# A decoder layer on one core: reordered engine programs, interleaved value and FFN products, and key blocks placed by DMA

## The diff under test

Each engine's `body` is put in a new order, with other lags: TensorE's pipeline is one step shorter (4 for 5), those of ScalarE, VectorE and GpSimd one longer (6 for 5). Attend products are issued singly, those of the two token halves in turn, and down products between them; gate and up products are issued by halves. The keys are copied once, and eight DMAs place them in `k_blk`, which is zeroed at the start. The exponents are worked out from the scan's result directly: VectorE makes two, GpSimd a third (`rwkv_decay`) and the limit of one (`rwkv_limit`). The hidden integers keep their offset in f16, and a ninth product for each half takes it out.

```diff
# SyncE
+            def place_keys(b, p, m):
+                wait(sp, kts_ready, b + 1)
+                wait(sp, st_ready, 5 * b - 5)
+                for h in range(HG):
+                    sp.dma_start(k_blk[p][h * DH:(h + 1) * DH, :, h * S:(h + 1) * S],
+                                 k_t[p][h * DH:(h + 1) * DH, :, :]).then_inc(k_placed[p], 16)
...
-                if s[3]: place_values(*s[3])
-                if s[0]: load_x(*s[0])
-                if s[6]: store(*s[6])
-                if s[1]: load_context(*s[1])
+                if s[8]: load_x(*s[8])
+                if s[11]: place_values(*s[11])
+                if s[10]: place_keys(*s[10])
+                if s[9]: load_context(*s[9])
+                if s[14]: store(*s[14])
# GpSimd
+            def rwkv_decay(b):
+                pool.wait_ge(pp_ready, b + 1)
+                wait(pool, e_ready[1], b)
+                pool.tensor_tensor(out=d_old[:, :, :], in0=pp[:, :, 0:T], in1=pp[:, :, 1:1 + T], op=ALU.subtract
+                                   ).then_inc(d_ready[1], 1)
+            def rwkv_limit(b):
+                pool.wait_ge(cur_exp_ready, b + 1)
+                wait(pool, e_ready[2], b)
+                pool.tensor_scalar(d_lim[:, :, :], d_cur[:, :, :], E_MAX, NEG_INF, ALU.min, ALU.max).then_inc(d_ready[2], 1)
...
+                if s[6]: ln_scale(2, s[6][0])
+                if s[1]: rwkv_limit(s[1][0])
+                if s[1]: rwkv_decay(s[1][0])
                 if s[4]: ln_scale(1, s[4][0])
                 if s[2]: ln_scale(0, s[2][0])
                 if s[1]: rwkv_den(s[1][0])
                 if s[0]: rwkv_dx(*s[0])
...
# ScalarE
-            def keys_blocked(b, p):
...
-                for h in range(HG):
-                    last = sc.activation(k_blk[p][:, :, h * S:(h + 1) * S],
-                                         pr[:, 0:G * S].rearrange("p (g s) -> p g s", g=G), ACT.Copy,
-                                         scale=head_mask[:, h:h + 1])
+            def keys_copied(b, p, m):
...
+                sc.activation(flat(k_t[p][:, :, :]), pr[:, 0:G * S], ACT.Copy).then_inc(kts_ready, 1)
...
-                sc.activation(flat(hq_t[:, j, :, :]), (pt, pu)[j][:, :].bitcast(f16), ACT.Identity,
-                              bias=magic_n[:, 0:1]).then_inc(hqts_ready, 1)
+                sc.activation(flat(hq_t[:, j, :, :]).bitcast(f32), (pt, pu)[j][:, :], ACT.Copy).then_inc(hqts_ready, 1)
# TensorE
-                for n in range(INNER // P):
-                    last = mm(pg[:, 0:C], hq_t[:, j, n, :], wd_q[:, n, :], start=n == 0, stop=n == INNER // P - 1)
+                mm(pg[:, 0:C], hq_t[:, j, part, :], wd_q[:, part, :], start=part == 0, stop=False)
+                if part == INNER // P - 1:
+                    mm(pg[:, 0:C], neg_half[:, :], wd_part[:, :], start=False, stop=True).then_inc(down_ready, 1)
...
+                if s[4]: down(s[4][0], 0, 0)
+                if s[3]: attend(s[3][0], s[3][1], s[3][2], 0, 2, 0)
+                if s[3]: attend(s[3][0], s[3][1], s[3][2], 1, 2, 0)
+                if s[3]: attend(s[3][0], s[3][1], s[3][2], 0, 2, 1)
+                if s[4]: down(s[4][0], 0, 1)
+                if s[3]: attend(s[3][0], s[3][1], s[3][2], 0, 3, 0)
+                if s[4]: down(s[4][0], 0, 2)
...
+                if s[3]: attention_transpose(s[3][0])
+                if s[4]: hidden_transpose(s[4][0], 1)
+                if s[2]: keys_transpose(s[2][0])
+                if s[4]: down(s[4][0], 0, 6)
+                if s[4]: down(s[4][0], 0, 7)
+                if s[3]: attention_out(s[3][0], 0)
+                if s[3]: attention_out(s[3][0], 1)
+                if s[1]: rwkv_out(s[1][0], 0)
+                if s[1]: rwkv_out(s[1][0], 1)
+                if s[0]: rwkv_in(s[0][0], 1, 0)
...
+                if s[4]: down(s[4][0], 1, 4)
+                if s[2]: score(s[2][0], s[2][1], s[2][2], 0)
...
+            schedule(pe, body, 4, warm)
# VectorE
-                v.tensor_tensor(out=z[:, :, :], in0=pk[:, :].rearrange("p (g t) -> p g t", g=G), in1=pp[:, :, 0:T],
-                                op=ALU.subtract).then_inc(z_ready, 1)
...
-                for g in range(G):
-                    last = v.tensor_scalar(dst[:, g, :], z[:, g, :], vec[:, c, g:g + 1], lim, ALU.add, op)
+                    v.tensor_tensor(out=d_new[:, :, :], in0=pk[:, :].rearrange("p (g t) -> p g t", g=G),
+                                    in1=pp[:, :, 1:1 + T], op=ALU.subtract).then_inc(d_ready[0], 1)
...
+                        last = v.scalar_tensor_tensor(out=d_cur[:, g, :], in0=pk[:, g * T:(g + 1) * T],
+                                                      scalar=vec[:, 4, g:g + 1], in1=pp[:, g, 0:T],
+                                                      op0=ALU.add, op1=ALU.subtract)
...
```

More of the change, by code:

```diff
@@ L146, in build @@
         kr = sb("kr", [S, C])
+        k_t = [sb(f"k_t{i}", [P, G, S]) for i in range(2)]
         k_blk = [sb(f"k_blk{i}", [P, G, FLATP]) for i in range(2)]
@@ L251, in build @@
         kt_ready = sem("kt_ready")
-        kblk_ready = sem("kblk_ready")
+        kts_ready = sem("kts_ready")
+        k_placed = [sem(f"k_placed{i}") for i in range(2)]
         x1t_ready = sem("x1t_ready")
@@ L677, in weight @@
             def weight(b, n):
-                dst, src, scale = ((e_new, d_new, 1.0), (e_old, d_old, -1.0), (e_cur, d_cur, 1.0), (e_r, rneg, 1.0))[n]
+                dst, src = ((e_new, d_new), (e_old, d_old), (e_cur, d_lim), (e_r, rneg))[n]
                 act.wait_ge(d_ready[n], b + 1)
                 wait(act, rw_ready, b)
-                sc.activation(dst[:, :, :], src[:, :, :], ACT.Exp, scale=scale).then_inc(e_ready[n], 1)
+                if n == 1:
+                    for g in range(G):
+                        last = sc.activation(dst[:, g, :], src[:, g, :], ACT.Exp, bias=wneg[:, g:g + 1])
+                    last.then_inc(e_ready[n], 1)
+                else:
+                    sc.activation(dst[:, :, :], src[:, :, :], ACT.Exp).then_inc(e_ready[n], 1)
             def reciprocal(b):
@@ L745, in body @@
             def body(s):
+                if s[3]: q_transposed(s[3][0], s[3][1])
+                if s[2]: weight(s[2][0], 3)
+                if s[2]: reciprocal(s[2][0])
+                if s[5]: hidden_scaled(s[5][0], 1)
+                if s[4]: attention_transposed(s[4][0])
+                if s[3]: keys_copied(*s[3])
+                if s[6]: ffn_apply(*s[6])
+                if s[1]: weight(s[1][0], 0)
+                if s[5]: hidden_integers(s[5][0], 1)
+                if s[1]: weight(s[1][0], 1)
+                if s[1]: weight(s[1][0], 2)
+                if s[4]: apply_attention(s[4][0], s[4][1])
+                tables("silu_and_others")
                 if s[2]: apply_rwkv(s[2][0], s[2][1])
@@ L845, in rwkv_in @@
                     if n == 1:
-                        wait(pe, kblk_ready, b - 1)
+                        wait(pe, kts_ready, b - 1)
                     if n == 2:
@@ L867, in queries @@
                     pe.wait_ge(x1ts_ready, b + 1)
-                    wait(pe, z_ready, b + 2 if b_next(b) else 0)
+                    wait(pe, d_ready[0], b + 2 if b_next(b) else 0)
+                    wait(pe, cur_exp_ready, b + 2 if b_next(b) else 0)
                 project(pk, x1_t, XQ, q_ready, j)
@@ L889, in keys_transpose, with score @@
                 last.then_inc(kt_ready, 1)
-            def score(b, p, n):
+            def score(b, p, m, n):
                 j, g, part = n // 4, n // 2 % 2, n % 2
@@ L936, in shifted_middle, with attend @@
                 last.then_inc(st_ready, 1)
-            def attend(b, p, m, j, q):
-                if q == 0:
+            def attend(b, p, m, j, q, s):
+                if q == 0 and s == 0:
                     pe.wait_ge(pt_ready, 5 * b + 5)
                     pe.wait_ge(v_placed[p], 16 * len(V_PIECES) * m + 16 * len(V_PIECES))
[L943 to L948, removed]
+                g, n = PAIRS[q][s]
+                k, c0 = ROWS[n], (g * HG + HEAD0[n]) * VW
+                last = mm(pb[j][:, c0:c0 + NHEAD[n] * VW], p_t[0:k, q, s, j * P:(j + 1) * P],
+                          v_blk[p][0:k, g, n, 0:NHEAD[n] * VW], start=q == 0 and s == 0,
+                          stop=q == 4 and s == 1, skip_group_check=True)
+                if q == 4 and s == 1:
                     last.then_inc(o_ready, 1)
@@ L968, in x2_transpose, with gate_product, up_product, ffn_product @@
                 last.then_inc(xqt_ready, 1)
-            def gate_product(b, u):
-                if u == 0:
+            def gate_product(b, u, g):
+                if u == 0 and g == 0:
                     if isinstance(b, int) and b == 0:
-                        pe.wait_ge(dve_setup, 5)
+                        pe.wait_ge(dve_setup, 6)
                     pe.wait_ge(xqts_ready, b + 1)
                     wait(pe, raw_ready[2], 2 * b)
[L976 to L980, removed]
+                if g == 0:
```

(95 more changed lines are left out.)

210 lines of the change are left out of this document (91 added, 119 removed).

## The program it belongs to

```python
def wkv(time_decay, u, k, v):            # linear recurrence over T, per channel
    w = -jnp.exp(time_decay)
    ...
    # pp' = max(pp + w, k); e1b = exp(pp + w - pp'); e2b = exp(k - pp')
    # aa' = e1b*aa + e2b*v; bb' = e1b*bb + e2b
    # y = (e1*aa + e2*v) / (e1*bb + e2), e1, e2 with u + k in place of k
...
rwkv = jax.nn.sigmoid(r) * wkv(time_decay, time_first, k, v)
x = _layernorm(x + rwkv @ Wo.T)

# cross attention on 77 context rows, 16 heads of 16; RMS norm and rope on q and k
attn = jax.nn.softmax(jnp.einsum('bhtd,bhsd->bhts', q, k) * scale, axis=-1)
x = _layernorm(x + jnp.einsum('bhts,bhsd->bhtd', attn, v).reshape(B, T, C) @ Wo.T)

# FFN, inner size 1024: inputs rounded to 127 steps a row, weights to -1, 0, 1 times a mean
gate = jax.nn.silu(_bitlinear(x, w_gate)); up = _bitlinear(x, w_up)
x = _layernorm(x + _bitlinear(gate * up, w_down))
```

## Baseline

| what | value |
|---|---|
| time, median of 3 runs | 1153.58 us (1147.87 to 1153.74) |
| span of the profiled execution | 1147.4 us; the run nearest to it took 1147.87 us |
| mean granted TensorE clock | 0.961 of full |
| TensorE busy | 1010.2 us, 88% |
| VectorE busy | 961.8 us, 84% |
| ScalarE busy | 890.4 us, 78% |
| GpSimd busy | 632.7 us, 55% |
| DMA | 36.90 MB, q1 11.6% of 16 engines |

### Its profile

How to read it: one execution, slowest core, us unless ns; L and a number is a source line. 1 busy time by engine, 2 the same in 40 slices (tenths; PEclk the granted TensorE clock), 3 DMA queues, 4 the chain that set the end, 5 groups by cost and what they waited for, 6 DMA issues and landing times. The chain is left out here.

```text
span 1147.4 us, 21276 instructions
## 1 busy us (share of the span) xinstructions
PE 1010.2 (88%) x6434; PEld 749.6 (65%) x6466; DVE 961.8 (84%) x2345; ACT 890.4 (78%) x1654; POOL 632.7 (55%) x1145
## 2 busy tenths in 40 slices
PE   2548899999999999999999999999999999998774
PEld 2336676777776676677776676677776676676551
DVE  2785899998999999999999999998899999895543
ACT  4265788888888888888888888888888888886755
POOL 4364655555566655655565665555566665654300
PEclk7788999999999999999999999999999999998986
DMA  6001101111011111111001111111001111100000
GB/s 228 19 4 24 25 25 33 33 35 34 8 30 34 34 33 33 33 34 34 15 23 35 34 33 33 34 34 35 17 21 34 35 33 33 33 17 12 13 10 18
DMA packets 83109, 36.90 MB, mean 32 GB/s; under 512 B 54837, under 2 KB 82485, under 8 KB 82997
## 3 DMA queue, kind: packets, MB, share of 16 engines
q1 hardware_dynamic: 82997, 35.56, 11.6%
HBM read 24.62 MB, written 8.39 MB: 29 GB/s over the span
## 5 line engine op out<-in xcount | busy, mean ns | idle before, releaser
L500 POOL TENSOR_TENSOR veps<-mv,ln_eps 128x2 f32<-128x2 f32 x96 | 18.9, 197 | 266.1 <-DVE mv L1115 266.1
L945 PEld LDWEIGHTS pb<-v_blk,p_t 128*128 128x128 f32 (+1 forms) x1280 | 149.4, 193 | 9.7 <-ACT p_t L704 9.7
L945 PE MATMUL pb<-v_blk,p_t 128*128 128x51 f32 (+2 forms) x1280 | 152.7, 276 | 2.1 <-ACT p_t L704 2.1
L675 ACT ACTIVATE gate_silu<-pg,gate_scale 128x512 f32<-128x512 f32 x128 | 88.0, 687 | 57.4 <-PE pg L989 55.9
L704 ACT ACTIVATE p_t<-pb 128x512 f32<-128x512 f32 x160 | 90.8, 589 | 43.8 <-PE pb L925 25.4
L1300 DVE TENSOR_REDUCE m_pad<-pb 128x4 bf16<-128x308 f32 x256 | 114.3, 469 | 10.4 <-PE pb L900 10.3
L1237 DVE TENSOR_TENSOR hid<-gate_silu,pu 128x512 f32<-128x512 f32 x128 | 87.7, 685 | 24.6 <-PE pu L989 20.5
L615 ACT ACT_TABLE_LOAD x74 | 94.9, 1283 | 1.3
L1123 DVE SCALAR_TENSOR_TENSOR mix<-dx,vec,x_t 128x256 f32<-128x256 f32 x192 | 86.1, 508 | 5.7 <-POOL dx L557 5.7
L564 POOL TENSOR_TENSOR den_cur<-e_cur,bb 128x512 f32<-128x512 f32 x32 | 37.8, 1182 | 94.1 <-DVE bb L1179 94.0
L850 PE MATMUL pk<-mix,w_sb 128*128 128x256 f32 x256 | 71.8, 407 | 17.0 <-DVE mix L1123 8.8
(11 more groups left out here) (180 smaller groups left out, 2923.6 us busy)
## 6 DMA issues: line engine op xcount, KB each, us to landing
x_t<-xt SPq DMA_DIRECT2D x32, 256.0 KB, 2.8
x_tok<-x SPq DMA_DIRECT2D x32, 256.0 KB, 3.1
out<-outb SPq DMA_DIRECT2D x32, 256.0 KB, 3.4
ctx_t<-ctxt SPq DMA_DIRECT2D x32, 77.0 KB, 3.2
w_sb<-wts SPq DMA_DIRECT2D x8, 256.0 KB, 6.6
v_blk<-v_sb SPq DMA_DIRECT2D x128, 9.6 KB
hid<-wg SPq DMA_DIRECT2D x1, 1024.0 KB, 7.5
hid_int<-wu SPq DMA_DIRECT2D x1, 1024.0 KB, 9.7
```

The costliest lines, as they stand in the source:

```text
L675: sc.activation(gate_silu[:, u % 2, :], pg[:, :], ACT.Silu, scale=gate_scale[:, u // 2:u // 2 + 1]).then_inc(sil_ready, 1)
L945: last = mm(pb[j][:, c0:c0 + NHEAD[n] * VW], p_t[0:k, q, s, j * P:(j + 1) * P], v_blk[p][0:k, g, n, 0:NHEAD[n] * VW], start=q == 0 and s == 0,
```

## On the chip

New time over old: 1.1253, so slower.

The changed kernel takes 1296.5 us (median of 4 runs, 1293.35 to 1298.87) against 1151.34 us for the kernel before: a ratio of 1.1253, 95% interval 1.1214 to 1.1292. In the steady stretch a step, taken as the mean spacing of ScalarE's `o_t` copies, grew from 32.22 to 37.56 us; 32 steps of 5.34 us are 171 us, more than the whole loss of 145 us, because the steps of the fill and the drain lose less: from the first `o_t` copy to the last it is 1000.8 us before and 1147.4 us after, 146.6 us more.

What follows compares the result with a forecast made beforehand. TensorE was taken to bound the kernel, busy 303.36 of 320 us. Savings of 0.2 us work and about 0.6 us waits a step, 26 us over 32 steps, plus a few in the drain, gave 1124 us, range 1085 to 1162.

Steps and rivals of the forecast that it cites:

- VectorE loses about 1 us of work a step: On VectorE, the 681 ns subtraction and its followers are folded into fewer passes, saving about 1 us a step.
- GpSimd's two more passes: On GpSimd, two added passes over 128x512 were to fit into its 12.6 us of free time a step.
- none of this is TensorE's, it only loosens waits: Changes on the other engines only loosen TensorE's waits; about 0.6 us of waits a step was counted as saved.
- the sum: Per step, 0.2 us of TensorE work and about 0.6 us of waits saved; 26 us over 32 steps.
- ScalarE's relief: On ScalarE, eight key copies of 422 ns become one short copy, saving about 2.8 us a step.
- GpSimd's added work: On GpSimd, two more passes over 128x512 a step, held by 12.6 us of free time.
- The row-maximum wait that was to go: TensorE's wait for VectorE's last row maximum, 0.8 us of the at most about 1.7 us a step can lose.
- Hiding weight loads behind down products: On TensorE, down products between attend products hide weight loads: 0.07 us at some seven places, 0.5 us a step.
- The rival that was named: Eight key DMA issues, about 6.8 us plus landing, delay first scores 1 us a step: about 1165 us; slower, chance 0.24.
- The drain: The final 97 us, with TensorE busy 64.04, gets one TensorE stage shorter, saving a few us.
- the two products more: On TensorE, two small added products a step, about 0.13 us each by eight in 1.04 us.

## Looking back

### Why the prediction was wrong

**The main cause.** The change reorders VectorE so that its six token-mix instructions of a step (`mix`, each with two operands in SBUF) run while GpSimd works back to back, and they wait for GpSimd. Over the whole run the mixes' mean went from 508 to 1381 ns and their busy time from 86.1 to 257.6 us, 171.5 us of VectorE, or 5.4 us in each of 32 steps. In the steady stretch VectorE's busy time went from 29.0 to 34.6 us a step, and the step from 32.22 to 37.56. That both grew alike proves nothing by itself; the experiments do. Moving only one of the three pairs of mixes to such a place in the kernel before, nothing else changed, cost 124 us (1149.59 to 1273.82 us). Moving all three pairs in the changed kernel to places where GpSimd rests brought them back to 495 ns and gave 89 of the 145 us (1296.5 to 1207.1 us). The step then fell by 2.91 us, although VectorE's mixes had become 5.8 us shorter: the rest of the loss lies elsewhere, in part in TensorE's clock.

**The step that failed.** The prediction said that VectorE loses about 1 us of work a step, that GpSimd's two more passes fit into its free time, and that none of this is TensorE's, it only loosens waits. VectorE's busy time rose by 5.6 us a step instead. The first two statements took durations of the old order and added them up, as if an instruction's time were its own. The freed instruction `qr` did fall from 1156 to 678 ns, but that is 0.48 us a step against 5.4 us lost at the mixes. The trace of before held the sign: one VectorE addition of two SBUF operands took 1156 ns where others of 128x512 elements took 674 to 692 ns, and GpSimd was at work beside it. To ask at which GpSimd instructions each moved mix would land would have put this loss among the ways to a slower kernel.

**Why a loss on VectorE was a loss of time.** VectorE counted as free, 291.81 us of 320. Free time over a step does not help an instruction with a deadline: the attention output `o_n` stands right behind the third pair of mixes, and TensorE's transpose waits for it. In the kernel before with the one pair moved, that wait rose from 0.2 to 2.6 us a step, and in the step looked at the granted clock was 0.50 from within the wait until four microseconds behind it: of the 4.24 us that the step grew, about half are waits of TensorE and half are products that took longer. In the changed kernel nearly all of it has the second form. This is the steady stretch of the kernel before (length in us; busy us and instructions of TensorE, of its weight loads, of VectorE, ScalarE and GpSimd; granted clock, DMA share, GB/s):

```profile
300.00:1050.00 750.00, 710.22 (x4669) 534.21 (x4692) 674.82 (x1679) 625.64 (x1185) 447.64 (x785) 1.00 0.12 30
```

TensorE's busy time went from 30.5 us a step (710.22 of 750 at 32.22) to 35.3 (705.64 at 37.56), its waits only from 1.6 to 2.1 us. In the steps looked at, the clock is 0.50 for about ten microseconds, until some three behind the late `o_n` (634 to 644 us in one). With all mixes moved it was 0.50 for seven, and in about every second step only. So mending the mixes mended part of the clock; how the late mixes keep it low is not shown step by step.

**TensorE's clock was not in the sum.** The steady clock before was 1.00, and the prediction kept it. In the new order it is 0.86. Part of that went with the mixes (0.94 with them moved); part comes from TensorE's own order. With the mixes mended and TensorE busy for the whole stretch, it still ran at 0.57 for 8 us in the run of attend products of 34 to 51 columns. Putting four products of 256 columns into that run gave 0.99 and 14 us (1207.1 to 1193.3 us). Adding six unread products of 512 columns a step gave 0.99 too, and the time did not rise (1201.8 us), so the run was not slow for having too much work. What in that run brings the clock down was not separated further. The Trainium skill, "TensorE: Matmul & The Clock Gate", section "Part 1: The HAM clock gate (the "warmup" mystery)", has the two levels of 1.2 and 2.4 GHz; the granted 0.50 and 1.00 are these.

**What was right.** ScalarE's relief: its busy time fell from 26.9 to 24.2 us a step (625.64 us of 750 at 32.22 us a step, 483.74 at 37.56), 2.65 us where 2.8 was forecast, though with some luck: the key copies alone gave about 2.1 us (22.7 us for 77 became 2.4 us for 8), and the two `hq_t` copies, which were not in the sum, gave 1.1 more (1183 and 1109 ns became 575 and 580); other instructions took some back. GpSimd's added work: 2.2 us a step by the same reckoning, and it did fit. Its long passes nearly kept their lengths (`newton_t` 1275 and 1264 ns, `qab` 1270 and 1329); three short ones on the keys grew (`krs` 219 to 546 ns, `knt` 219 to 510, `kr` 620 to 799). The row-maximum wait that was to go did go. But TensorE's waits as a whole did not fall: in the kernel with the mixes moved and the run broken by those four products, four waits of 1.9 us a step stand where before five waits, on other engines' results too, came to 1.6 us (37.1 us in 23.3 steps). Hiding weight loads behind down products: there, 24 attend products with five down products among them took about 3.0 us, where before 24 alone took 2.85 us; that is the half microsecond forecast, and it was swallowed: TensorE's busy time a step did not fall by 0.2 us but rose, to 31.6 us in that kernel.

**The rival that was named did not come.** Eight key transfers were to make the first scores wait 1 us in each step, at 1165 us. (Added to the forecast of 1124 us, 32 such waits give 1156; where the other 9 come from is not said.) From the timeline of the changed kernel:

```profile
605.49 5.12 SPq L367 DMA_DIRECT2D k_blk<-k_t  x8
...
613.58 0.30 PE L923 MATMUL pb<-k_blk,q_t 128*128 128x308 bf16 x1
```

The issues took 5.12 us, not 6.8, landing about 1.8 us, and the first score began with no wait, about 1 us after the last block was in. In the kernel with the mixes moved and the run broken, where the step is 33.70 us, no wait of TensorE for the blocks is listed either.

**The drain.** A few us were forecast, and no run shows them apart: the last 97 us of the changed kernel hold as much of TensorE's work as before (63.34 and 64.04 us). With the mixes moved and the run broken, the profiled execution less 32 steps is 1185.9 minus 1078.4, 107.5 us, against 1147.9 minus 1031.0, 116.9 us, before. These 9 us hold the fill, and steps at both ends that are not of the steady length.

**What stays open.** That best variant is still 44 us above the kernel before, 33.70 against 32.22 us a step. TensorE's busy time is 31.6 us a step there (703.71 of 750) against 30.5 before, and its waits some 0.3 us more. In the kernel with the mixes moved alone, a step at full clock behind one at half clock took 32.45 us, so the new orders can run about as fast as the old; whether in every step is not shown. What of the 44 us is the clock, the longer queue in front of `o_n` and `qr`, or the two products more was not tried.

### What to carry to other kernels

Before moving a VectorE instruction with operands in SBUF, look up in the timeline which GpSimd instructions run at its new place; its duration in the rows holds for the old place only, and waiting for GpSimd showed here as a longer instruction (487 to 1403 ns), not as idle time. Such a move pays or costs by the moment, so test it with that one line moved alone: edits that change when GpSimd runs, even on TensorE, can undo each other (80 and 81 us apart, 50 together). And when products are reordered, read the granted clock of each stretch: here it stood at half in a run of products with 34 to 51 columns, although the engine was busy throughout.

### What the runs showed of the hardware

- VectorE can be held across several GpSimd instructions: a pair of mixes took 4.80 us while four ran back to back, 0.88 us beside a resting GpSimd. GpSimd's long instructions hardly lengthened (`newton_t` 1275 ns before and 1264 after, `qab` 1270 and 1329), some short ones did (`krs` 219 to 546 ns).
- A `tensor_scalar` with one f32 operand, SBUF to SBUF, waited in the same way: 341 ns at the least, 3165 at the longest.
- The granted clock fell to 0.50 while TensorE was busy without a gap (632 to 636 us of the changed kernel). With the mixes moved, four products of 256 columns put into that run of products brought the steady mean from 0.94 to 0.99 and 14 us of time; six unread ones a step, added to it, brought the mean to 0.99 as well and cost no time (1207.1 and 1201.8 us, within the noise).
- A wait of 2.64 us ended at 623.87 us, and the granted clock was 0.50 from 622 to 628 us (the kernel before with one pair of mixes moved).
